# Copying the last head's output one exponential earlier in a fused attention and feed-forward kernel

### What is the reference?

```python
# x: (4, 2048, 256); H, DH = 16, 16
qkv = (x @ w_qkv + b_qkv).reshape(b, n, 3, H, DH).transpose(2, 0, 3, 1, 4)
q, k, v = (qkv[0], qkv[1], qkv[2])
# the last 1369 tokens of q and k: _rope_apply(..., sin, cos)
scale = 1.0 / jnp.sqrt(jnp.asarray(DH, dtype=x.dtype))
attn = jnp.einsum('bhqd,bhkd->bhqk', q, k) * scale
attn = jax.nn.softmax(attn, axis=-1)
out = jnp.einsum('bhqk,bhkd->bhqd', attn, v)
out = out.transpose(0, 2, 1, 3).reshape(b, n, c)
return out @ w_proj + b_proj
```

### Which lines change?

ScalarE runs the copy of the last head's output after the exponential of tile 3 of the new head. Before, it ran it after that of tile 4 (`kb == 1` and `qb == 0`, with four tiles to each `kb`). The first head has nothing to copy, as before.

```diff
+O_AFTER = 3
...
                         act.wait_ge(t_psum, g.times(TILES_S, i + 1))
                         nc.scalar.activation(pt[kb % 2][:, qb * CHUNK:(qb + 1) * CHUNK],
                                              ps[:, bank_of_t(g.c, i), :], ACT.Exp).then_inc(p_ready, 1)
-                        if not g.static(0) and kb == 1 and qb == 0:
+                        if not g.static(0) and i == O_AFTER:
                             out_of_psum(g.back(1))
                         if i == M_AFTER and not g.static(G - 1):
                             maxima(g.c + 1)
```

### What did one profiled run look like?

One profiled execution on the slowest core, in us unless ns is written; L12 is line 12 of the kernel. 1 busy time (PEld: TensorE's weight loads), 2 busy tenths in 40 slices (PEclk: granted clock), 3 DMA queues, 4 the chain that ended last, 5 costly groups with the idle time before them and its releaser, 6 DMA issues.

```text
span 3620.7 us, 69056 instructions
## 1 busy us (share of the span) xinstructions
PE 3395.5 (94%) x27752; PEld 1527.1 (42%) x27752; DVE 3315.4 (92%) x3547; ACT 2666.9 (74%) x4946; POOL 740.3 (20%) x823
## 2 busy tenths in 40 slices
PE   7768999999999999999999999999999969999998
PEld 4343333333333333333333333333333336677665
DVE  7898999999999999999999999999999919888897
ACT  4342888888888888888888888888888854444444
POOL 5881000001000000000000000000000006665554
PEclk9885999999999999999999999999999989999999
DMA  5442112222111111111111111111111111211110
GB/s 164 142 170 93 57 64 70 71 75 68 65 61 46 62 58 62 60 48 41 41 60 64 69 53 47 49 45 53 58 66 64 41 46 48 76 50 43 40 34 21
DMA packets 134509, 230.64 MB, mean 64 GB/s; under 512 B 29510, under 2 KB 84006, under 8 KB 121894
## 3 DMA queue, kind: packets, MB, share of 16 engines
q1 hardware_dynamic: 124972, 217.82, 17.9%
q10 hardware_dynamic: 9216, 8.39, 0.7%
HBM read 156.33 MB, written 68.16 MB: 62 GB/s over the span
## 4 chain that ended last, share of the span: by engine, by line
PE 83%; DVE 7%; ACT 4%; issue 3%; DMA 1%; POOL 1%; SPq 0%; ACTq 0%; POOLq 0%; DVEq 0%
PE ps L629 36%; PE ps L682 32%; PE ps L762 8%; PE ps L772 3%; DVE arena L988 2%; DVE arena L993 1%; PE ps L732 1%; ACT arena L846 1%; PE ps L669 1%; ACT arena L855 1%; DVE arena L1011 1%; DVE arena L981 1%; POOL arena L1212 1%; DMA arena<-in_xT 1%; ACT v_all L913 1%
## 5 line engine op out<-in xcount | busy, mean ns | idle before, releaser
L1011 DVE TENSOR_REDUCE arena<-ps 128x1 f32<-128x1024 f32 x2048 | 2495.9, 1222 | 112.7 <-PE ps L629 97.0
L855 ACT ACTIVATE arena<-ps 128x512 f32<-128x512 f32 x4096 | 2226.0, 598 | 357.4 <-PE ps L669 272.6
L629 PE MATMUL ps<-kst,qst 48*128 48x512 f32 x4096 | 1518.6, 451 | 28.1 <-DMA qst<-qk_parts 23.7
L669 PE MATMUL ps<-qst,kst 51*128 51x512 f32 x4096 | 1490.3, 447 | 0.0
L682 PE MATMUL ps<-arena 128*32 128x256 f32 x16384 | 1308.7, 392 | 71.0 <-ACT arena L846 67.1
L629 PEld LDWEIGHTS ps<-kst,qst 48*128 48x128 f32 x4096 | 613.5, 187 | 884.9 <-DVE arena L1011 719.4
L682 PEld LDWEIGHTS ps<-arena 128*32 128x32 f32 x16384 | 326.2, 108 | 795.3 <-issue 456.6
L669 PEld LDWEIGHTS ps<-qst,kst 51*128 51x128 f32 x4096 | 605.0, 185 | 11.1 <-ACT arena L855 8.1
L1266 POOL TENSOR_TENSOR arena<-arena,ones 128x16 bf16<-128x16 f32 x64 | 14.3, 223 | 2425.0 <-DVE arena L1016 2425.0
L762 PE MATMUL ps<-wgT,arena 128*128 128x352 f32 x512 | 196.4, 465 | 15.6 <-ACT arena L896 15.6
L772 PE MATMUL ps<-wdT,arena 128*128 128x256 f32 (+1 forms) x768 | 181.2, 385 | 17.6 <-ACT arena L903 16.4
(11 more groups left out here) (104 smaller groups left out, 2208.6 us busy)
## 6 DMA issues: line engine op xcount, KB each, us to landing
qk_parts<-arena SPq DMA_DIRECT2D x32, 1024.0 KB, 7.4
kst<-qk_parts SPq DMA_DIRECT2D x128, 256.0 KB
qst<-qk_parts SPq DMA_DIRECT2D x128, 256.0 KB
kst<-qk_parts SPq DMA_DIRECT2D x128, 128.0 KB
qst<-qk_parts SPq DMA_DIRECT2D x128, 128.0 KB
att<-arena SPq DMA_DIRECT2D x256, 34.0 KB
arena<-in_xT SPq DMA_DIRECT2D x16, 512.0 KB, 8.2
arena<-in_x SPq DMA_DIRECT2D x32, 256.0 KB
```

Source lines behind the costliest of these rows:

```text
L629: mm = nc.tensor.matmul(ps[:, i % S_BANKS, :], q[SROW:SROW + STACK, qt * P:(qt + 1) * P], k[SROW:SROW + STACK, kc * CHUNK:(kc + 1) * CHUNK ...
L669: nc.tensor.matmul(ps[:, bank_of_t(g.c, i), :], kst[g.u % 2][first:first + ROWS, kb * P:(kb + 1) * P], qst[g.u % 2][first:first + ROWS, qb ...
L855: nc.scalar.activation(pt[kb % 2][:, qb * CHUNK:(qb + 1) * CHUNK], ps[:, bank_of_t(g.c, i), :], ACT.Exp).then_inc(p_ready, 1)
L1011: nc.vector.tensor_reduce(mx[g.u % 2][:, i // 2, i % 2:i % 2 + 1], ps[:, bank:bank + 2, :].rearrange("p b t -> p (b t)"), AX.X, ALU.max).t ...
```

### How fast was the old version?

| | |
|---|---|
| time, median of three runs | 3625.91 us (3617.44 to 3625.99) |
| the profiled execution: its time / span | 3622.5 us / 3620.7 us |
| mean granted TensorE clock | 0.975 of full speed |
| TensorE matmul, busy | 3395.5 us (94%) |
| VectorE, busy | 3315.4 us (92%) |
| ScalarE, busy | 2666.9 us (74%) |
| reductions of the S tiles (L1011), VectorE | 2048 of 1222 ns mean; idle before them 112.7 us |
| exponentials (L855), ScalarE | 4096 of 598 ns mean; idle before them 357.4 us |
| products with the values (L682), TensorE | busy 1308.7 us; idle before them 71.0 us |
| copies of a head's output (L846), ScalarE | 64 of 591 ns median, from 383.7 to 2943.0 us |

### What was predicted before the run?

The prediction took TensorE's loop and VectorE's reductions, in step at about 1.23 us a pair, to bound the attention. Saving 0.79 us at each of 63 heads, about 50 us, it forecast 3577 us, range 3565 to 3596 us.

### What happened to the run time?

The kernel now needs 1.4% less time.

| | before | after |
|---|---|---|
| time, median of four runs | 3623.15 us (3617.44 to 3625.99) | 3571.74 us (3567.22 to 3574.58) |
| ratio to before, 95% interval | | 0.9861 (0.9846 to 0.9876) |
| span of the profiled execution | 3620.7 us | 3572.8 us |
| TensorE's wait for the copy, 63 heads | 67.1 us | 16.4 us |
| VectorE idle before reductions, ended by a score tile | 97.0 us | 46.9 us |

The kernel before ran once more beside the changed one, so its median is now one of four runs. The time fell by 51.4 us, TensorE's wait for the copy by 50.7 us and VectorE's idle time by 50.1 us. The durations hardly changed: the reductions still take 1222 ns, the exponentials 598 ns, and the copy 606 ns at the median against 591 ns.

A forecast was written before the change was run, and what follows sets the result against it.

The forecast's parts named there:

- The copy is not late for its data, only for its turn: Change of heads: output bank complete near 1525.02 us, copy started at 1526.04; moved forward, it can start about 1525.25.
- the likelier setback: At the copy, ScalarE waits a little for the old head's last product, cutting the gain to some 30 us.
- 0.79 us at each of 63 heads are saved, 0.26 us stay: TensorE released near 1525.94 instead of 1526.73 us at a change of heads; about 50 us saved in all.
- Time that TensorE loses at a change of heads is lost for good: Attention: VectorE's reductions and TensorE's loop run in step, a pair in about 1.23 us, neither with slack.
- four reductions in 4.92 us: VectorE's line in the attention, taken to show one pair of score tiles in about 1.23 us, without slack.
- The wait is for the copy: TensorE's 1.05 us before the new head's first product with the values awaits the output copy; 67.1 us at 63 heads.
- The way to the slower side: Fifth exponential, held back by the copy, delays the next score tile: 63 times 0.49 us lost, giving 3657 us.

### Why was the prediction right?

The main cause of the gain is one wait on the engine that sets the pace: TensorE's pause at each change of heads, before the first product that overwrites the output bank, fell from 1.05 to 0.25 us. Over 63 heads that is 67.1 us before and 16.4 us after, 50.7 us less, and the kernel's time fell by 51.4 us, from 3623.15 to 3571.74 us. The forecast was 3577 us. By the runs' interval the gain is between 45 and 56 us, so that wait and time agree to within 1 us is closer than these runs can show.

- *The copy is not late for its data, only for its turn.* Right. The copy now starts 0.84 us after the old head's last product started (0.87 were forecast, against 1.66 before), and ScalarE does not wait for that product, but once, behind the last head. So the likelier setback that was named, a wait of ScalarE for that product with a gain of only 30 us, did not come. One place earlier it does: with the copy behind the third exponential ScalarE waited 15.4 us for that product, the new head's first product waited 39.9 us more than in the changed kernel for the fourth exponential, and the kernel took 3594 us. Behind the fourth exponential is the best of the four places between exponentials that were run.
- *0.79 us at each of 63 heads are saved, 0.26 us stay.* Right in size: 16.4 us at 63 heads are 0.26 us each.
- *Time that TensorE loses at a change of heads is lost for good, because neither it nor VectorE has slack.* Right in effect, wrong in one of its two reasons. TensorE has no slack: with the reductions cut to half of their columns, VectorE was idle for 1120.8 us and the kernel only about 11 us faster, so TensorE sets the pace. VectorE has some. Its four reductions in 4.92 us were read as its limit, but where TensorE had shorter products and ran at its full clock, reductions of the same size came every 1.14 us, not every 1.233, and a head took 37.09 us, not 40.00. Even there the place of the copy was worth 0.81 us a head, because VectorE, which then set the pace, waited behind the pause. In the kernel before, VectorE's 1.13 us of idle time was an effect of TensorE's pause, not a second cost. The forecast did not suffer, since the engine that paused is the one that sets the pace.
- *The wait is for the copy.* Right, and it is the wait, not ScalarE's order, that cost the time. When the copy read a constant tile and TensorE did not wait for it, the kernel with the copy in its old place took 3558.9 us, 63 us less than with the wait, and moving the copy gained 10.7 us more, not 51.
- *The way to the slower side, a fifth exponential held back that delays a score tile at every head.* Did not happen: behind the copy ScalarE is idle for 0.23 us before the exponential of tile 6, waiting for TensorE; before it was 0.72 us. So ScalarE has caught up by then, and TensorE's products waited 4.0 us in all for exponentials, against 3.9 us before.
- *What the prediction left out: the clock.* Its price for a longer pause was the length of the pause. With the copy one place later than before, the pauses grew by 31 us in all and the kernel by 269 us, to 3891 us, because the granted clock fell to 1.2 GHz after part of them. With the wait taken out of that same order the clock stayed at 2.4 GHz and the kernel took 3558.6 us. At 1.05 us and at 0.25 us a pause it stayed at 2.4 GHz from 400 to 2890 us, in the kernel before and the changed one, so nothing of that stands in the result.

### What carries over to other kernels?

When an engine that is not the bottleneck releases the one that is, look at what stands in front of the releasing instruction in its queue: an instruction whose data comes later than the releasing one's, and which nobody needs yet, belongs behind it. The price is read from the pause itself, times its count, as long as the bottleneck engine has no slack to make it up and its clock holds; with the longest pauses here it did not, and the time grew by several times the pauses. Of two instructions that the same consumer needs, put the one first whose data is there first; moving the release still further forward only turns the wait into one for the other. And an engine whose instructions stand end to end is not for that at its limit: look at how far apart they start where nothing holds them up.

### What did the runs show of the hardware?

A pause of TensorE can cost several times its length. In the run with the copy one place later than before, one pause of 1.54 us, after work without a gap, was followed by a granted clock of 0.50 from about 555.6 to 572.6 us, with TensorE busy all that time, and a pair of score tiles took 2.16 us and not 1.233; other pauses of that length in the same run left the clock at 1.00. In the kernel before, pauses of 1.05 us, once in 40.6 us (64 copies from 383.7 to 2943.0 us), left it at 1.00 from 400 to 2890 us. The Trainium skill, in "TensorE: Matmul & The Clock Gate", Part 1, has the clock at one of two levels, 1.2 or 2.4 GHz, by how busy TensorE has been; the trace agrees with the two levels, 0.50 and 1.00 in these stretches.

Less work for TensorE alone was not less time. With the products with the values cut to a quarter of their columns in all but two of a head's sixteen key blocks, the kernel took 3578 us with the copy in its new place and 4198 us in its old one, at a mean granted clock of 0.86 and 0.54 from 400 to 2700 us, against 1.00 for the full products in the kernel before and the changed one. Why the clock fell so much further with the copy in its old place was not settled.

VectorE's busy time can hide slack. A reduction of 128x1024 elements lasts 1.22 us on average in the changed kernel, and eleven of them behind a pause stand end to end in 13.56 us. With the shorter products and TensorE at its full clock, eleven took 12.64 us and thirteen 14.84 us, one in about 1.14 us, though each still lasted 1.22 us on average: each begins before the one ahead of it has ended. So VectorE, which the profile of the changed kernel shows busy for 2399.1 of the 2490 us from 400 to 2890 us, still had slack there, by an estimate from the 40.00 and 37.09 us a head some 2.9 us a head.
